# Three joints of a two-stage kernel overlapped, its first pass put in another step order, and the first gates computed inside the attention pass

## The chip, the cores and the metric

The kernel runs on eight cores of one Trainium2 chip. Every core works on one image of its own, and no core waits for another. The metric is device time in microseconds (us) of the slowest core. All data is float32. Each engine of a core (TensorE or PE, VectorE or DVE, ScalarE or ACT, GpSimd or POOL, and SyncE or SP, which issues the transfers) runs a program of its own; they meet through semaphores.

## The reference

Per image: a deformable convolution, an attention in which every channel of a token is a row, and a mixture of eight experts of which each token takes two. Cut to what matters:

```python
y = x + dcnv3(layer_norm(x))                    # 56 x 56 x 64, 16 groups, 3 x 3 taps, bilinear samples
                                                # dcnv3 ends with out @ out_w.T + out_b
x = y + (gelu(layer_norm(y) @ fc1_w.T + fc1_b) @ fc2_w.T + fc2_b)      # 64 -> 256 -> 64
t = tokens(x)                                   # 3136 tokens of 64 channels
n = layer_norm(t)
Q, K, V = n @ Wq + bq, n @ Wk + bk, n @ Wv + bv
t = t + softmax(Q[i] K[j] / 8) @ V              # a 64 x 64 matrix per token
n = layer_norm(t)
cw = two largest of softmax(n @ gate_w + gate_b), the others 0
t = t + sum over e of cw[e] * (gelu(n @ W1[e] + b1[e]) @ W2[e] + b2[e])
```

## The kernel before

The kernel has two stages, written as two blocks. A block ends with a barrier: all engines finish before any starts on the next.

**The convolution stage** (lines 186 to 975) samples. It leaves the sampled values of the last of its tiles in SBUF (samp, last sum on POOL, L886); SP stores them to DRAM (store_samples, L411) and loads them back as tokens on 128 partitions (s_in, load_samples, L405). Both stand at the end of SP's program in this stage, so the barrier waits for them.

**The token stage** (from L976) has three parts.

The *first pass* takes the tokens in seven blocks b: six of 512 tokens (128 partitions by 4 columns) and a last one of 64. A step t of the loop does a different part for each of several blocks. The parts of a block, in the order in which they depend on each other:

- samp_transposes(b) on PE (tile tr_s), samp_copy on ACT, out_projection on PE (tile tm, from w_out); first_sum on DVE (L1559) adds the input, to which POOL has added a bias (bias_x, L1737).
- norm_first("h", b) on DVE (L1527 to L1535, five operations), the power -0.5 on POOL (rstd, L1732), bias_u on POOL (L1744), norm_second on DVE (xn, L1553), h_transposes on PE (tr_h), h_copy on ACT, fc1 on PE (fc_a), gelus on ACT (g), fc2 on PE (a second tile, also printed as tm, from w_fc), second_sum on DVE (L1566).
- norm_first and norm_second of kind "n" in the same way, n_transposes on PE (tr_n), nt_copy on ACT (nt). project(0) on PE makes kq_ps from nt; prepare(0) on ACT and DVE and diagonal(0) on POOL (qd, L1752) make the first operands of the attention.

Each of tr_s, tr_h, tr_n, both tm, fc_a exists once. So fc2(b) waits for gelus(b) and for second_sum(b-1), out_projection(b) for first_sum(b-1), and fc1(b) for gelus(b-1). In step t PE does these in this order:

```python
h_transposes(t - 2); samp_transposes(t); out_projection(t - 1)
n_transposes(t - 5); fc1(t - 2); fc2(t - 3)
```

DVE does first_sum(t-1), norm_first("h", t-1), second_sum(t-4), norm_first("n", t-4), norm_second("h", t-1), norm_second("n", t-4). project(0) stands after the steps of t = 10.

The *attention* goes over 49 units n of 64 tokens in groups q of four: scores (s_ps) on PE, exps on ACT, sums (a_ps) on PE, collect (y, nd) and once per group attend (rden, att, u) on DVE, permute (mix_ps) on PE, one diagonal(q) on POOL.

The *mixture* goes over the blocks c and experts e. For a block: norm of kind "c" (DVE, POOL), c_transposes and gate on PE (misc), c_copy (nt_c) and gate_exp (ge) on ACT, gate_first (L1618 to L1636) and gate_second (L1642 to L1654) on DVE, gate_transposes on PE, gate_copies (g_rows) on ACT; SP sends the gates to DRAM (g_dram, L1147) and loads each of them back on 128 partitions (gates, L1142). hidden (fc_c) on PE, a Gelu on ACT (he), gated on DVE (he times gates, L1664) and expert (moe_ps) on PE follow. The loop starts at c = -1, a round in which only the gates of block 0 are made.

All PE operations have line L1167 or L1172 and all ACT operations L1396, since helpers issue them; they are told apart by tile.

Of the kernel before, what the change touches and what calls it, by code (L numbers as in the profile page):

```python
# [12 lines left out]
ALU = mybir.AluOpType  # L13
# [123 lines left out]
class TokenInputs:  # L137


    def __init__(self, nc, ctx, sem):  # L140
        def sb(name, shape):
            return ctx.enter_context(nc.sbuf_tensor(name, shape, F32))

        self.ident = sb("ident", [128, 128])
        self.w_out = sb("w_out", [TP, TP])
        self.vec2 = sb("vec2", [TP, 2])
        self.w_fc1 = sb("w_fc1", [TP, HID])
        self.w_fc1b = sb("w_fc1b", [HID // 2, 2])
# [10 lines left out]
        self.samp_stored = sem("samp_stored")  # L159

# [21 lines left out]
def of_tile(v, b):  # L182

    m, start = rows_of(b), first_column(b) * TP
    return v[start:start + m * columns(b)].rearrange("(l p) c -> p l c", p=m)


def conv_stage(nc, d, samp_dram, px_dram, sem, tokens_in):
    with ExitStack() as ctx:
# [37 lines left out]
        samp = sb("samp", [LT, 2, NLT, C])  # L227
# [19 lines left out]
        s_zero = sem("zeroed")  # L247
        s_first_tap = sem("first_tap_added")
# [28 lines left out]
        s_add = sem("unit_added")  # L277
# [74 lines left out]
        def _(sp):  # L352
# [44 lines left out]
            def token_end(b):  # L397
                return first_column(b) * TP + rows_of(b) * columns(b)

            def load_samples(done, before):  # L400

                for b in range(NTB):
                    if block_start(before) < token_end(b) <= block_start(done):
                        m, first = rows_of(b), first_column(b)
                        sp.dma_start(tokens_in.s_in[0:m, first:first + columns(b)], of_tile(samp_dram, b)).then_inc(tokens_in.samp_loaded[b], 16)  # L405

            def store_samples(t):

                sp.wait_ge(s_add, (t + 1) * G)
                m = tile_tokens(t)  # L410
                sp.dma_start(samp_dram[block_start(t):block_start(t + 1)].rearrange("(l p) c -> p l c", p=m),  # L411
                             samp[0:m, t % 2, 0:tiles(t)]).then_inc(s_store, 16)

            for u in range(GROUPS):
# [262 lines left out]
        def _(dve):  # L677
# [116 lines left out]
            V.memset(samp[:], 0.0).then_inc(s_store, 16)  # L794
            statistics(0)
# [53 lines left out]
        def _(pool):  # L849
# [77 lines left out]

            for v in (xpad, px_raw, py_raw, ml, py):
# [11 lines left out]
            for t in range(NBLK):  # L940
                for g in range(G):
# [13 lines left out]
                    for i in range(first, min(first + TAPS_PER_GROUP, len(pool_taps))):  # L955
                        add_tap(i)
            collect(GROUPS - 1, tile_number(NBLK - 1, G, 0) + 2)


def token_stage(nc, d, samp_dram, g_dram, out, sem, tokens_in):  # L960
    with ExitStack() as ctx:
# [16 lines left out]
        ones = sb("ones", [1, TP])  # L978
        half_power = sb("half_power", [TP, NT])
# [69 lines left out]
        s_init = sem("token_zeroed")  # L1049
# [4 lines left out]
        s_xb = sem("x_biased")  # L1054
# [58 lines left out]
        MEMSETS = 6  # L1113
# [4 lines left out]
        T_AT, L_AT, O_AT, W_AT = 0, 1, 4, 5  # L1118

# [10 lines left out]
        def _(sp):  # L1130
            for dst, name in LATE:
# [33 lines left out]
        def _(pe):  # L1165
# [183 lines left out]
            pe.wait_ge(s_init, MEMSETS)  # L1349
            for t in range(NTB + 5):  # L1350
                if 0 <= t - 2 < NTB:
                    h_transposes(t - 2)
                if t < NTB:
                    samp_transposes(t)
                if 0 <= t - 1 < NTB:
                    out_projection(t - 1)
                if 0 <= t - 5 < NTB:
                    n_transposes(t - 5)
                if 0 <= t - 2 < NTB:
                    fc1(t - 2)  # L1360
                if 0 <= t - 3 < NTB:
                    fc2(t - 3)
                if t == NTB + 3:
                    project(0)
            for n in range(NU):
# [6 lines left out]
                if k == 2 and q >= 1:  # L1372
                    permute(q - 1)
            sums(NU - 1)
            permute(NG - 2)
            permute(NG - 1)
            for c in range(-1, NTB + 1):
                for e in range(E):
                    k = c * E + e
                    if 0 <= c < NTB and e % 2 == 0:  # L1380
# [13 lines left out]
        def _(act):  # L1394
# [86 lines left out]
            act.wait_ge(s_init, MEMSETS)  # L1481
# [9 lines left out]
            act.wait_ge(s_late, LATE_CONSTS)  # L1491
            prepare(0)
# [6 lines left out]
            for c in range(-1, NTB + 1):  # L1499
# [13 lines left out]
        def _(dve):  # L1513
# [55 lines left out]
            def prepare(q):  # L1569
# [13 lines left out]
                V.tensor_tensor(zq[:, 0:n], m_a[:, 0:n], m_b[:, 0:n], ALU.min).then_inc(s_pr, 1)  # L1583

# [90 lines left out]
            V.memset(ones[:], 1.0).then_inc(s_init, 1)  # L1675
            V.memset(half_power[:], -0.5).then_inc(s_init, 1)
            V.memset(vst[:], 0.0).then_inc(s_init, 1)
            V.memset(g_w[:], 0.0).then_inc(s_init, 1)
            V.memset(x_in[UT:TP, NCOL - 1], 0.0).then_inc(s_init, 1)
            V.memset(s_in[UT:TP, NCOL - 1], 0.0).then_inc(s_init, 1)  # L1680
            dve.wait_ge(s_init, MEMSETS)
            for h in range(2):
                V.memset(vst[h * C:(h + 1) * C, :, :, h, :, 1], 1.0).then_inc(s_init, 1)
            for t in range(1, NTB + 4):
# [3 lines left out]
                if t >= 4:  # L1688
# [4 lines left out]
                if t >= 4:  # L1693
                    norm_second("n", t - 4)
            dve.wait_ge(s_late, LATE_CONSTS)
            prepare(0)
# [8 lines left out]
            norm_first("c", 0)  # L1705
            norm_second("c", 0)
# [3 lines left out]
            for c in range(-1, NTB + 1):  # L1710
# [17 lines left out]
        def _(pool):  # L1728
# [5 lines left out]
            def bias_x(b):  # L1734
                n, first = columns(b), first_column(b)
                pool.wait_ge(s_x[b], 16)
                nc.gpsimd.tensor_tensor(x_in[:, first:first + n], x_in[:, first:first + n],  # L1737
                                        bias_rows[:, 0:1].to_broadcast([TP, n, C]), ALU.add).then_inc(s_xb, 1)

# [16 lines left out]
            pool.wait_ge(s_init, MEMSETS)  # L1756
            pool.wait_ge(s_const, CONSTS)
            for b in range(2):
                bias_x(b)
            for k, (kind, b) in enumerate(NORMS):  # L1760
                if (kind, b) == ("c", 0):
                    pool.wait_ge(s_late, LATE_CONSTS)
                    for q in range(NG):
                        diagonal(q)
                rstd(k, columns(b))
                if (kind, b) == ("n", 3):
                    pool.wait_ge(s_rs, k + 1)
                    nc.gpsimd.memset(nt[C:C + 1], 1.0).then_inc(s_ones, 1)
                    pool.wait_ge(s_ones, 1)
# [75 lines left out]
```

## Time and profile before

| what | value |
|---|---|
| time, median of 3 runs (lowest, highest) | 1353.29 us (1352.7, 1355.2) |
| the profiled execution, its time | 1355.15 us |
| its span, first to last instruction of the slowest core (core 4) | 1353.4 us |
| spans of the eight cores | 1341.8 to 1353.4 us |
| mean granted TensorE clock of the cores | 0.958 to 0.966 |
| busy: PE, DVE, ACT, POOL | 1206.9, 1138.8, 1040.8, 705.2 us |

A row of the timeline gives the start in us, the duration in us, the engine, the line, the operation, out<-in, shape and count; in brackets stands how long the engine was idle before it and what ended that. A clock of 1.00 is TensorE at 2.4 GHz, 0.50 at 1.2 GHz. Names lose their buffer numbers.

### The profile page before, as it was taken

The numbers are of one execution on the slowest core, as the hardware profiler recorded it, in microseconds if no ns is written. First come the engines' busy times: TensorE is split into PE (matmuls) and PEld (weight loads), VectorE is DVE, ScalarE is ACT, GpSimd is POOL, SyncE is SP. The second block draws the span as 40 slices with busy tenths as digits, with TensorE's granted clock in tenths as the row PEclk, the third lists the DMA queues.
The fourth block names the chain that finished last, engine by engine and source line by source line (L and its number), as shares of the span: only waits on it lengthen the run. The fifth ranks groups of instructions, "written<-read, shape, count | busy, mean of one in ns | idle before, by whom it ended". The sixth has DMA issues, their size and how long they took to land. (4 is left out here: it accounts for less than half of the span.)

```text
span 1353.4 us, 26003 instructions; the slowest of 8 cores (1341.8 to 1353.4 us)
## 1 busy us (share of the span) xinstructions
PE 1206.9 (89%) x9169; PEld 990.8 (73%) x9169; DVE 1138.8 (84%) x4087; ACT 1040.8 (77%) x1087; POOL 705.2 (52%) x871
## 2 busy tenths in 40 slices
PE   5798889898999899999989999999859699995998
PEld 3788889888889898888989998899847333332344
DVE  7699998999989999999999999999846387876763
ACT  3799898898888888889889799999623577773554
POOL 2899987777777754554454455555334232320000
PEclk9999999999999999999999999999966699996998
DMA  1898999887988888899878799999510000001344
GB/s 39 195 226 215 232 239 229 217 225 215 229 221 224 218 220 226 208 228 229 236 214 217 194 242 222 226 235 236 127 32 1 1 1 1 1 1 63 131 135 139
DMA packets 67995, 226.31 MB, mean 167 GB/s; under 512 B 24193, under 2 KB 26331, under 8 KB 67859
## 3 DMA queue, kind: packets, MB, share of 16 engines
q1 hardware_dynamic: 67864, 224.64, 65.6%
q8 instruction: 73, 1.20, 0.4%
q14 instruction: 58, 0.48, 0.1%
HBM read 221.09 MB, written 3.53 MB: 166 GB/s over the span
## 5 line engine op out<-in xcount | busy, mean ns | idle before, releaser
L507 PE MATMUL t_ps<-tab,hx 112*124 112x116 f32 (+1 forms) x7200 | 843.5, 277 | 67.7 <-DVE acc L832 52.2
L507 PEld LDWEIGHTS t_ps<-tab,hx 112*124 112x124 f32 (+1 forms) x7200 | 813.0, 190 | 106.4 <-DVE acc L832 85.1
L832 DVE CUSTOM_DVE_ANT_0 t_ps<-t_ps,hy 124x261 f32<-124x261 f32 (+1 forms) x1600 | 637.3, 461 | 58.5 <-PE t_ps L507 57.9
L616 ACT ACTIVATE ab<-ab,hat_bias 112x1488 f32<-112x1488 f32 (+1 forms) x336 | 459.6, 1405 | 43.2 <-DMA ab<-px_dram 42.2
L873 POOL TENSOR_TENSOR dy<-iota_y,py 128x522 f32<-128x522 f32 x224 | 221.0, 987 | 300.8 <-DVE hx L789 300.7
L832 DVE DVE_READ_ACCUMULATOR2_ANT acc<- 124x1 f32 (+1 forms) x1600 | 225.1, 141 | 0.0
L897 POOL TENSOR_TENSOR hy<-dy,mask 128x522 f32<-128x522 f32 x224 | 213.5, 974 | 10.7 <-ACT dy L610 7.7
L789 DVE TENSOR_SCALAR hx<-ab 112x1488 f32<-112x1488 f32 (+1 forms) x224 | 209.1, 933 | 10.0 <-ACT ab L616 9.9
L624 ACT ACTIVATE hx<-ab 112x1488 f32<-112x1488 f32 (+1 forms) x112 | 147.0, 1312 | 15.2 <-PE t_ps L507 14.9
L1396 ACT ACTIVATE e<-s_ps 128x1024 f32<-128x1024 f32 x98 | 95.0, 1021 | 42.2 <-PE s_ps L1167 42.1
L606 ACT ACTIVATE dy<-dy 128x1044 f32<-128x1044 f32 (+1 forms) x112 | 108.6, 970 | 18.4 <-POOL dy L873 18.4
L610 ACT ACTIVATE dy<-dy 128x1044 f32<-128x1044 f32 (+1 forms) x112 | 109.9, 981 | 3.6
L1752 POOL TENSOR_TENSOR qd<-zq,slot 128x512 f32<-128x512 f32 x49 | 49.6, 1042 | 113.2 <-DVE zq L1583 113.2
L1167 PE MATMUL s_ps<-qd,kst 32*128 32x512 f32 x392 | 75.8, 659 | 14.5 <-POOL qd L1752 13.1
L1732 POOL TENSOR_TENSOR stat<-stat,half_power 128x4 f32<-128x4 f32 (+1 forms) x21 | 20.7, 983 | 126.7 <-DVE stat L1535 126.7
L925 POOL TENSOR_TENSOR x<-x,tap_product 64x224 f32<-64x224 f32 x96 | 66.5, 693 | 7.5
L1167 PEld LDWEIGHTS s_ps<-qd,kst 32*128 32x128 f32 x392 | 23.2, 188 | 60.1 <-issue 35.9
L1396 ACT ACTIVATE he<-fc_c,w_1b 128x512 f32<-128x512 f32 (+1 forms) x56 | 34.1, 638 | 39.8 <-PE fc_c L1167 39.7
L1664 DVE TENSOR_TENSOR he<-he,gates 128x512 f32<-128x512 f32 (+1 forms) x56 | 33.6, 631 | 34.9 <-ACT he L1396 21.7
L922 POOL TENSOR_TENSOR tap_product<-xpad,dw_taps 64x224 f32<-64x224 f32 x96 | 59.6, 621 | 4.0
L1589 DVE TENSOR_TENSOR y<-a_ps,slot 128x512 f32<-128x512 f32 x49 | 33.7, 688 | 28.1 <-PE a_ps L1167 28.1
L1593 DVE TENSOR_REDUCE nd<-y 128x64 f32<-128x512 f32 x49 | 52.0, 1061 | 1.7
(162 smaller groups left out, 918.0 us busy)
## 6 DMA issues: line engine op xcount, KB each, us to landing
ab<-px_dram SPq DMA_DIRECT2D x192, 651.0 KB, 6.9
ab<-px_dram SPq DMA_DIRECT2D x144, 504.0 KB, 7.4
gates<-g_dram SPq DMA_DIRECT2D x28, 512.0 KB, 6.0
px_dram<-px_raw SPq DMA_DIRECT2D x4, 279.0 KB
x_in<-in_x_dram SPq DMA_DIRECT2D x6, 128.0 KB, 8.6
s_in<-samp_dram SPq DMA_DIRECT2D x6, 128.0 KB, 7.7
out_dram<-o_sb SPq DMA_DIRECT2D x6, 128.0 KB, 6.0
px_dram<-px_raw SPq DMA_DIRECT2D x3, 216.0 KB
```

Of the source, the lines that this page charges most:

```text
L507: i = nc.tensor.matmul(t_ps[0:m, n % 2, p, 0:YC], hx[:, g % 2, first:first + m], tab[:, g * YC:(g + 1) * YC], start=True, stop=True)
L606: nc.scalar.activation(dy_of(u), dy_of(u), ACT.Abs).then_inc(s_da, 1)
L610: nc.scalar.activation(dy_of(u), dy_of(u), ACT.Relu, scale=-1.0, bias=1.0).then_inc(s_dr, 1)
L616: nc.scalar.activation(v, v, ACT.Abs, bias=hat_bias[:, 0:1]).then_inc(s_ab, 1)
L624: nc.scalar.activation(third(hx, u, 2), third(ab, u, 2), ACT.Relu, scale=-1.0, bias=1.0).then_inc(s_hxa, 1)
L789: V.tensor_scalar(third(hx, u, k), third(ab, u, k), 1.0, 0.0, ALU.subtract, ALU.min).then_inc(s_hx, 1)
L832: i = V.tensor_tensor_reduce(out=tv, in0=tv, in1=hy[0:m, g % 2, l], scale=1.0, scalar=0.0, op0=ALU.mult, op1=ALU.add, accum_out=acc[0:m, g ...
L873: i = Q.tensor_tensor(dy_of(u)[:, at], iota_y[0:LT, :].unsqueeze(1).unsqueeze(1).to_broadcast([LT, n, P, RY]), of_block(py, u)[:, at], ALU ...
L897: i = Q.tensor_tensor(hy[:, u % 2, at], dy_of(u)[:, at], of_block(mask, u)[:, at], ALU.mult)
L925: Q.tensor_tensor(dst, dst, over_tokens(vec[:, 2:3]) if k == 0 else product, ALU.add).then_inc(s_tap, 1)
L1167: return nc.tensor.matmul(dst, lhs, rhs, start=start, stop=stop, **kw)
L1396: return nc.scalar.activation(dst, src, f, **kw)
```

## The change

Four things change.

1. **Convolution to token stage.** The last store and load of samples move from the end of the convolution's SP program to the start of the token stage's; the load of the earlier tiles goes one tile earlier. The seven bias_x additions move from POOL's token program into its convolution program (tile t = 4, one in each even group). Three small memsets move to the start of the convolution; the memsets of vst and g_w go behind DVE's step t = 2; one is dropped. The memset of nt's row of ones (L1768) moves from the middle of the pass to the start of POOL's token program. ACT begins with an operation on a scratch tile (unread) that loads the Gelu table.
2. **First pass.** PE's and DVE's steps are written in another order. project(0) comes two steps earlier, prepare(0) ahead of the last two blocks; the first diagonals move from POOL to DVE.
3. **Attention to mixture.** norm("c", 0), c_transposes(0), gate(0), gate_first(0) and gate_second(0) go into the last units of the attention (T_UNIT = 45, L_UNIT = 46); hidden(0, 0) and gate_transposes(0) go ahead of the last permute; norm("c", 1) follows the last attend; the loop starts at c = 0.
4. POOL makes diagonals 1 to 11 ahead of the rstd of ("c", 0), and the last one behind it.

```diff
@@ conv_stage, SP
-            sp.wait_ge(s_store, 16 * NBLK)
-            load_samples(NBLK - 1, NBLK - 2)
-            store_samples(NBLK - 1)
-            sp.wait_ge(s_store, 16 * (NBLK + 1))
-            load_samples(NBLK, NBLK - 1)
@@ token_stage, SP
-            for dst, name in LATE:
+            store_samples(sp, samp_dram, tokens_in, NBLK - 1)
+            for dst, name in LATE[:4]:
+                sp.dma_start(flat(dst[:]), d[name]).then_inc(s_late, 16)
+            sp.wait_ge(tokens_in.samp_stored, 16 * (NBLK + 1))
+            load_samples(sp, samp_dram, tokens_in, NBLK)
+            for dst, name in LATE[4:]:
@@ PE
+                if 0 <= t - 1 < NTB:
+                    out_projection(t - 1)
+                if t < NTB:
+                    samp_transposes(t)
                 if 0 <= t - 2 < NTB:
                     h_transposes(t - 2)
-                if t < NTB:
-                    samp_transposes(t)
-                if 0 <= t - 1 < NTB:
-                    out_projection(t - 1)
+                if 0 <= t - 3 < NTB:
+                    fc2(t - 3)
+                if 0 <= t - 2 < NTB:
+                    fc1(t - 2)
                 if 0 <= t - 5 < NTB:
                     n_transposes(t - 5)
-                if 0 <= t - 2 < NTB:
-                    fc1(t - 2)
-                if 0 <= t - 3 < NTB:
-                    fc2(t - 3)
-                if t == NTB + 3:
+                if t == NTB + 1:
                     project(0)
...
+                if n == T_UNIT:
+                    c_transposes(0)
+                if n == L_UNIT:
+                    gate(0)
             sums(NU - 1)
             permute(NG - 2)
+            hidden(0, 0)
+            gate_transposes(0)
             permute(NG - 1)
-            for c in range(-1, NTB + 1):
+            for c in range(NTB + 1):
@@ ACT
+            A(unread[:], half_power[:, 0:1], ACT.Gelu)
...
+                if t == NTB + 1:
+                    A(unread[:], half_power[:, 0:1], ACT.Exp)
+                if t == NTB + 1:
+                    act.wait_ge(s_late, LATE_CONSTS)
+                    prepare(0)
...
+                if n == T_UNIT:
+                    c_copy(0)
+                if n == L_UNIT + 1:
+                    gate_exp(0)
+            A(unread[:], half_power[:, 0:1], ACT.Gelu)
+            gate_copies(0)
@@ DVE
-                if t >= 4:
+                if 0 <= t - 5 < NTB - 1:
+                    norm_second("n", t - 5)
+                if 0 <= t - 4 < NTB:
                     second_sum(t - 4)
                     norm_first("n", t - 4)
                 if t - 1 < NTB:
                     norm_second("h", t - 1)
-                if t >= 4:
-                    norm_second("n", t - 4)
+                if t - 4 == NTB - 1:
+                    norm_second("n", NTB - 1)
+                if t == 2:
+                    zeros_and_ones()
+                if t == NTB + 2:
+                    dve.wait_ge(s_late, LATE_CONSTS)
+                    prepare(0)
+                    first_diagonals()
...
+                if n == L_UNIT + 1:
+                    gate_first(0)
+                if n == L_UNIT + 2:
+                    gate_second(0)
                 if n:
                     collect(n - 1)
...
+                if n == T_UNIT - 3:
+                    norm_first("c", 0)
+                if n == T_UNIT - 2:
+                    norm_second("c", 0)
             collect(NU - 1)
             attend(NG - 2)
             attend(NG - 1)
+            norm_first("c", 1)
+            norm_second("c", 1)
@@ POOL
-            pool.wait_ge(s_init, MEMSETS)
             pool.wait_ge(s_const, CONSTS)
-            for b in range(2):
-                bias_x(b)
+            pool.wait_ge(s_init, EARLY_MEMSETS)
+            nc.gpsimd.memset(nt[C:C + 1], 1.0).then_inc(s_ones, 1)
```

PE, one full step of the first pass before (the two tiles printed tm are out_projection, from w_out, and fc2, from w_fc):

```order
L1167 MATMUL tr_h<-ident,xn 128x128 x2
L1167 MATMUL tr_s<-ident,s_in 128x128 x2
L1167 MATMUL tm<-w_out,samp_t 128x128 x2
L1167 MATMUL tr_n<-ident,xn 64x128
L1172 MATMUL tr_n<-ident,xn 64x128 x3
L1167 MATMUL fc_a<-h_t,w_fc 128x256 x4
L1167 MATMUL tm<-w_fc,g 128x64 x8
```

The same step in the change:

```order
L1192 MATMUL tm<-w_out,samp_t 128x128 x2
L1192 MATMUL tr_s<-ident,s_in 128x128 x2
L1192 MATMUL tr_h<-ident,xn 128x128 x2
L1192 MATMUL tm<-w_fc,g 128x64 x8
L1192 MATMUL fc_a<-h_t,w_fc 128x256 x4
L1192 MATMUL tr_n<-ident,xn 64x128
L1197 MATMUL tr_n<-ident,xn 64x128 x3
```

fc2 went from the end of a step to its middle, ahead of fc1, the n transposes and the next step's out_projection.

DVE at the end of the pass in the change (L1615 to L1624 is prepare(0), L1630 the first diagonals, L1594 xn, L1607 second_sum; before, prepare(0) followed the last xn and the diagonals were POOL's):

```order
L1615 TENSOR_REDUCE k_ext<-kq 128x4
L1616 TENSOR_REDUCE k_ext<-kq 128x4
L1618 TENSOR_SCALAR k_cut<-k_ext,split 128x8
L1620 TENSOR_TENSOR m_a<-kq,k_cut 128x256
L1621 TENSOR_TENSOR m_b<-kq,k_cut 128x256
L1624 TENSOR_TENSOR zq<-m_a,m_b 128x256
L1630 TENSOR_TENSOR qd<-zq,slot 128x512 x4
L1594 TENSOR_TENSOR xn<-xc,stat 128x256
L1607 TENSOR_TENSOR u<-ub,tm 128x64
```

Two xn, a second_sum and the last norm now stand behind prepare(0) and four diagonals.

ACT at the end of the attention in the change (e are the exps of the units, two each; before, nt_c, ge and g_rows all stood behind the last e):

```order
L1427 ACTIVATE e<-s_ps 128x1024 x2
L1427 ACTIVATE nt_c<-misc 128x256
L1427 ACTIVATE e<-s_ps 128x1024 x4
L1427 ACTIVATE ge<-gl 128x32
L1427 ACTIVATE e<-s_ps 128x1024 x2
L1427 ACT_TABLE_LOAD
L1427 ACTIVATE unread<-half_power 128x1
L1427 ACTIVATE g_rows<-misc 32x128
L1427 ACTIVATE he<-fc_c,w_1b 128x512
```

nt_c and ge went in among the last units' exps; g_rows, which SP's store of the gates waits for, stands behind the last of them.

## Rows read from the trace of the kernel before

**Rows 1.** Windows of core 4: busy PE, PEld, DVE, ACT, POOL (instructions), clock, DMA.
```profile
1000.00:1025.00 25.00, 20.96 (x114) 17.50 (x114) 14.77 (x35) 7.65 (x13) 10.16 (x13) 0.73 0.00 1
1025.00:1050.00 25.00, 23.09 (x110) 18.05 (x110) 15.92 (x41) 8.87 (x14) 11.93 (x9) 0.64 0.00 1
1050.00:1075.00 25.00, 14.65 (x59) 7.26 (x59) 7.94 (x24) 11.02 (x19) 7.53 (x8) 0.54 0.00 1
```

**Rows 2.** Timeline where the convolution ends and the token stage starts.
```profile
979.47 0.38 SPq L411 DMA_DIRECT2D samp_dram<-samp  x1
...
981.30 0.92 SPq L405 DMA_DIRECT2D s_in<-samp_dram  x2
...
982.97 0.36 SPq L1132 DMA_DIRECT2D lower<-in_c_lower_dram  x1
...
983.38 0.91 DVE L1677 MEMSET vst<- 128x1024 f32 x1 [0.16 <-issue]
...
984.69 1.19 PE L1167 MATMUL tr_s<-ident,s_in 128*128 128x128 f32 x4 [7.31 <-DVE s_in L1680]
...
988.61 0.42 DVE L1559 TENSOR_TENSOR u<-x_in,tm 128x256 f32<-128x256 f32 x1 [3.25 <-PE tm L1167]
```

**Rows 3.** Timeline of the first pass: pieces of a step on POOL, DVE, PE, ACT.
```profile
991.14 1.03 POOL L1732 TENSOR_TENSOR stat<-stat,half_power 128x4 f32<-128x4 f32 x1 [5.07 <-DVE stat L1535]
...
992.21 0.94 DVE L1553 TENSOR_TENSOR xn<-xc,stat 128x256 f32<-128x256 f32 x1 [1.14 <-POOL stat L1732]
...
1018.25 1.06 PE L1167 MATMUL tm<-w_out,samp_t 128*128 128x128 f32 x4
...
1020.63 1.63 PE L1167 MATMUL fc_a<-h_t,w_fc 64*128 64x256 f32 x8
...
1022.27 1.97 PE L1167 MATMUL tm<-w_fc,g 128*128 128x64 f32 x16
...
1025.96 0.71 PE L1167 MATMUL tm<-w_out,samp_t 128*128 128x128 f32 x4
...
1027.41 1.14 PE L1167 MATMUL fc_a<-h_t,w_fc 64*128 64x256 f32 x8
...
1035.48 2.08 PE L1167 MATMUL fc_a<-h_t,w_fc 64*128 64x256 f32 x8
...
1037.67 1.26 ACT L1396 ACTIVATE g<-fc_a,w_fc1b 128x512 f32<-128x512 f32 x2 [1.06 <-PE fc_a L1167]
...
1044.07 3.67 PE L1167 MATMUL tm<-w_fc,g 128*128 128x64 f32 x16
```

**Rows 4.** Timeline of the end of the first pass.
```profile
1039.16 5.43 POOL L1768 MEMSET nt<- 1x6400 f32 x1
...
1049.18 1.02 ACT L1396 ACTIVATE nt<-tr_n 64x1024 f32<-64x1024 f32 x1 [4.32 <-PE tr_n L1172]
...
1051.70 0.21 DVE L1566 TENSOR_TENSOR u<-ub,tm 128x64 f32<-128x64 f32 x1
...
1056.80 1.00 ACT L1396 ACTIVATE kst<-kq_ps,split 128x256 f32<-128x256 f32 x2
...
1058.77 1.28 ACT L1396 ACT_TABLE_LOAD   x1
...
1060.85 4.04 POOL L1752 TENSOR_TENSOR qd<-zq,slot 128x512 f32<-128x512 f32 x4 [7.10 <-DVE zq L1583]
...
1064.99 2.09 PE L1167 MATMUL s_ps<-qd,kst 32*128 32x512 f32 x8 [8.51 <-POOL qd L1752]
```

**Rows 5.** Timeline from the attention to the mixture.
```profile
1236.63 0.43 DVE L1553 TENSOR_TENSOR xn<-xc,stat 128x256 f32<-128x256 f32 x1 [1.12 <-POOL stat L1732]
...
1241.01 0.63 PE L1167 MATMUL misc<-ident,g_w 128*32 128x128 f32 x2 [5.83 <-DVE g_w L1654]
...
1243.59 1.22 PE L1167 MATMUL misc<-ident,xn 128*128 128x128 f32 x4
...
1248.41 0.69 DVE L1664 TENSOR_TENSOR he<-he,gates 128x512 f32<-128x512 f32 x1 [5.55 <-DMA gates<-g_dram]
```

More of the change, by code:

```diff
@@ L185, in of_tile, with token_end, load_samples, store_samples @@
     return v[start:start + m * columns(b)].rearrange("(l p) c -> p l c", p=m)
+def token_end(b):
+    return first_column(b) * TP + rows_of(b) * columns(b)
+def load_samples(sp, samp_dram, tokens_in, done):
+    for b in range(NTB):
+        if block_start(done - 1) < token_end(b) <= block_start(done):
+            m, first = rows_of(b), first_column(b)
+            sp.dma_start(tokens_in.s_in[0:m, first:first + columns(b)], of_tile(samp_dram, b)).then_inc(tokens_in.samp_loaded[b], 16)
+def store_samples(sp, samp_dram, tokens_in, t):
+    sp.wait_ge(tokens_in.sums_collected, (t + 1) * G)
+    m = tile_tokens(t)
+    sp.dma_start(samp_dram[block_start(t):block_start(t + 1)].rearrange("(l p) c -> p l c", p=m),
+                 tokens_in.samp[0:m, t % 2, 0:tiles(t)]).then_inc(tokens_in.samp_stored, 16)
 def conv_stage(nc, d, samp_dram, px_dram, sem, tokens_in):
@@ L1118, in token_stage @@
         T_AT, L_AT, O_AT, W_AT = 0, 1, 4, 5
+        T_UNIT, L_UNIT = NU - 4, NU - 3
         def pairs(c):
@@ L1498, in _ @@
                     prepare(q + 1)
-            for c in range(-1, NTB + 1):
+                if n == T_UNIT:
[4 more added lines that the diff above has]
+            gate_copies(0)
+            for c in range(NTB + 1):
                 for e in range(E):
@@ L1583, in prepare, with first_diagonals @@
                 V.tensor_tensor(zq[:, 0:n], m_a[:, 0:n], m_b[:, 0:n], ALU.min).then_inc(s_pr, 1)
+            def first_diagonals():
+                dve.wait_ge(s_pr, PRS)
+                for k in range(GU):
+                    i = V.tensor_tensor(qd[:, 0, k], zq[:, k].unsqueeze(1).to_broadcast([TP, 8, C]),
+                                        slot[:, 0].unsqueeze(2).to_broadcast([TP, 8, C]), ALU.mult)
+                i.then_inc(s_qd, 1)
             def collect(n):
@@ L1673, in finish, with zeros_and_ones @@
                 V.tensor_tensor(o_sb[:, c % 2, 0:n], u[:, first:first + n], out_ps[:, 0:n * C].rearrange("p (l c) -> p l c", c=C), ALU.add).then_inc(s_o, 1)
[L1675 to L1684, printed above, removed]
+            def zeros_and_ones():
+                V.memset(vst[:], 0.0).then_inc(s_init, 1)
+                V.memset(g_w[:], 0.0).then_inc(s_init, 1)
+                dve.wait_ge(s_init, EARLY_MEMSETS + 2)
+                for h in range(2):
+                    V.memset(vst[h * C:(h + 1) * C, :, :, h, :, 1], 1.0).then_inc(s_init, 1)
+            for t in range(1, NTB + 5):
                 if t - 1 < NTB:
@@ L1709, in _ @@
             attend(NG - 1)
-            for c in range(-1, NTB + 1):
+            norm_first("c", 1)
+            norm_second("c", 1)
+            for c in range(NTB + 1):
                 for e in range(E):
@@ L1762, in _ @@
                     pool.wait_ge(s_late, LATE_CONSTS)
-                    for q in range(NG):
+                    for q in range(1, NG - 1):
                         diagonal(q)
                 rstd(k, columns(b))
[L1766 to L1769, printed above, removed]
+                if (kind, b) == ("c", 0):
+                    diagonal(NG - 1)
                 if kind == "h":
                     bias_u(b)
-                    if b + 2 < NTB:
-                        bias_x(b + 2)
 def build(nc, d, out):
```

69 lines of the change are left out of this document (33 added, 36 removed).

## The prediction

> **What bounds the kernel now.** I read the windows first. In the first pass of the token stage no engine is full: from 1000 to 1050 PE is busy 44 of 50 us, but at a granted clock of 0.73 and 0.64, and from 1050 to 1075 it is busy 14.7 of 25 at 0.54 [rows 1]. Part of the pass thus runs at 1.2 GHz and part at 2.4 GHz, and PE's busy time is long because of it. The timeline then shows chains instead of a bound engine, at three places. At the first joint SP's store and load hold the block's barrier: the store is issued at 979.47, the load is through at 982.22, the next stage's first instructions come 0.75 later, and PE still waits for DVE's memsets until 984.69 [rows 2]. The first sum of the pass (F0) starts at 988.61. At the end of the pass PE waits 8.51 before the first scores at 1064.99, a time in which ACT loads a table and POOL makes four diagonals [rows 4]. At the third joint PE waits 5.83 for the gates on DVE, and DVE then 5.55 for the gates' way through DRAM [rows 5]. The attention between these places is not touched but for its last units, so a gain is read as two numbers: how much earlier the first scores come, and how much shorter the way is from the first scores to the first gated expert (1248.41).
>
> **Joint 1.** Without SP's wait the barrier needs what it needed before, 0.75 after the last sum, so the new stage starts at about 980.2 (the store was issued at 979.47; SP's part is no longer in it). The store takes as long as before, and its reload is only of the last tokens. No memset stands before PE, so samp_transposes(0) goes at 980.3 rather than 984.69. ACT's Gelu load of 1.28 [rows 4], with its small operation, ends at about 981.7 and is a little later than the transposes; after it come samp_copy and out_projection(0), now ahead of samp_transposes(1). F0 is then 983.35: **5.3 earlier**. What is moved into the convolution (seven additions on POOL, three memsets) I cost at nothing: POOL is busy half of the span and waits there for DVE in each group; without that cover it would be some 6.6 us, seven times the 0.94 of an addition-like operation of that shape [rows 3]. The memset of 5.43 now stands ahead of POOL's first rstd [rows 4]: from 980.2 it ends at 985.65, and the first variance is there 2.53 after F0 [rows 2, 3], at 985.9. It is just hidden; each us by which F0 comes earlier still is lost to it.
>
> **First steps.** From first_sum to rstd it is 2.53, rstd 1.03, and xn takes 0.94 beside POOL's addition [rows 3]; the next first_sum follows at once, since out_projection now stands at the head of the step. F1 = 983.35 + 4.55 = 987.9. F2 comes after the moved memsets (0.91 for vst [rows 2], 1.75 with the others): 994.15. F3 waits for fc1(0), its Gelu, fc2(0) and fc1(1): 998.65 with PE at 2.4 GHz, 1001.25 at 1.2 GHz.
>
> **The loop of the new order.** From the fourth step on, fc2(t-3) stands ahead of fc1, n_transposes and the next out_projection, and it waits for second_sum(t-4) to leave the one tm tile, while second_sum stands on DVE behind norm_first("h", t-1), which stands behind first_sum(t-1). That closes a loop: first_sum to norm_first's end 2.5, xn of n 0.45 (an estimate from xsq's like shape; alone it takes about half of the 0.94), second_sum 0.42, then fc2, fc1, n_transposes and out_projection, and the next first_sum 0.1 later. At 1.2 GHz: 3.4 + 3.67 + 2.08 + 2.38 (from 1018.25 to 1020.63) = **11.5**. At 2.4 GHz: 3.4 + 1.97 + 1.14 + 1.45 (from 1025.96 to 1027.41) + 0.1 = **8.1** [rows 3]. The steps of before took 7.2 to 8.6. So the step itself gets no shorter; what is gained is that project(0) stands two steps earlier. F3 to F4 has no n part yet (6.6 or 9.65). F6 = 998.65 + 6.6 + 8.1 + 8.05 = 1021.4, or 1001.25 + 9.65 + 11.5 + 11.1 = 1033.5.
>
> **The tail, from F6 to the first scores.** The path is: to second_sum(3) 2.0; fc2(4) 3.67; fc1(5) 2.08; n_transposes(2) 1.4; nt_copy 1.02 and the two gelus 1.26; fc2(5) 3.67; fc1(6), half as long, 1.2; n_transposes(3) 1.4; nt_copy 1.02; gelus(6) 0.6; the Exp load 1.28 and its operation 0.2; kst, kq and DVE's prepare, 4.05 from 1056.80 to 1060.85; the diagonals, 4 x 0.69 by the one DVE operation of that shape that multiplies in SBUF [rows 5] instead of POOL's 4.04; xn(n, 5) 0.45; the short last norm 2.3 (from 1051.70); the last transposes and nt_copy 1.1 [rows 3, 4]. That is 31.4, with 0.65 for waits between engines 32.05. With PE at 2.4 GHz the PE parts fall by 5.75: 26.3. The first scores are at 1047.7 (PE at 2.4 GHz all through) or 1065.6 (at 1.2 GHz all through).
>
> Between these I choose by the clock of before: from 1000 to the first scores the granted clock averages 0.65 [rows 1], so 30% at the upper level. 1065.6 - 0.30 x 17.9 = 1060.2, a gain of **4.8** over 1064.99. The new order makes PE wait in each step as the old one did, so I see no ground for another clock, but both ends stay for the range.
>
> The Trainium skill ("ScalarE: Activation LUTs", What ACT_TABLE_LOAD costs) puts 1.38 us of drain beside a load of 1.28. The load at 1058.77 lay beside DVE's work and shows no drain; with it the first scores would be about 1.4 later, 1061.6.
>
> **Joint 3.** Before: xn("c", 1) at 1236.63, then DVE's work on the gates, the gate transposes at 1241.01, the store, the load, the first gated expert at 1248.41 [rows 5]. In the change the gates of block 0 are worked out among the last units, and only their way through DRAM (about 7 from the transposes on) stands behind the last exps. Transposes now go at about 1231, so the gates would land near 1238.5. By then another chain is later: xn("c", 1), c_transposes(1), its copy, gate(1), hidden(0, 1), which stands ahead of expert(0) on PE. In the trace it takes 4.8 from 1243.59 on, up to the gated expert. xn("c", 1) stays near 1236.6: DVE loses the gate work ahead of the transposes (4.4, from 1236.63 to 1241.01) but the same work now delays the last collects, and the norm of block 0 delays one attend by about 1.6. So expert(0) can go at 1236.6 + 0.4 + 4.8 + 1, near 1242.9 where it was 1248.4: **5.5**. Bounds: 3, if all the moved DVE work delays the last collects; 8, if the gates' way through DRAM ends last. I take the middle one, since the chain's pieces have rows of their own. POOL's diagonals and rstd are in another order only where POOL is idle.
>
> **The sum.** 4.8 + 5.5 = 10.3. On the profiled execution (span 1353.4, with 1.75 around it 1355.15) that is 1344.9. The median of before, 1353.29, lies 1.86 below the profiled execution, and the forecast for a median is 1353.29 - 10.3 = **1343.0**.
>
> **Rivals.**
> - *The pass at the upper clock* (20%). The pieces run back to back more often, PE keeps 2.4 GHz, and the first scores come at 1047.7: 17.3 + 5.5, **1330.5**. For it: the stretch with the denser PE work had the higher clock [rows 1]. Against it: the loop leaves PE waiting 3.4 in each step.
> - *The pass at the lower clock* (18%). First scores at 1065.6, and only joint 3 counts: 1353.29 + 0.6 - 5.5 = **1348.4**. For it: the clock was lowest where PE waited most, and the new order concentrates waits in one place.
> - *Joint 3 gives nothing* (9%): the change does not do what it says there. The gates' store is issued by SP only after g_rows, which stands behind the last exps on ACT; if DVE's moved work delays the last units by what it saves, only 4.8 are left: **1348.5**.
> - *Slower, through the new loop* (5%). DVE's part of the loop grows. The xn of 0.94 at 992.21 was beside POOL's addition [rows 3], and in the new order DVE works on two other blocks whenever POOL runs the two rstd of a step (1.03 each): up to 2.06 in each of three steps and, at half, in the two after them, some 7 to 8 in all; I take 7, with PE at the lower clock. First scores at 1072.6, joint 3 gives 5.5: **1355.4**. It decides once a step takes over about 13 us.
> The Trainium skill ("SBUF — State Buffer", Who interferes with whom) says that a DVE instruction with two SBUF inputs and a GpSimd instruction that reads SBUF exclude each other. The trace agrees, with 0.94 for xn; by that page alone the last rival would be the forecast.
>
> **How the numbers follow.** The forecast has 48%. The range runs from the upper-clock case, 1330.5, to 1350, which takes in the lower clock and the empty joint 3 with a smaller share of the other term. About 0.2%, 2.7 us, can be told from no change. Faster by more than that: the forecast, the upper clock, and nearly all of the lower clock and the empty joint, 0.87. Within: 0.08, where two of the poor ends meet. Slower: 0.05.
>
> **What the changed profile would show.** F0 near 983.4; a step of 8 to 11.5 us with fc2 waiting for u from second_sum; the clock of the pass near 0.65; first scores near 1060, with DVE's xn ahead of them instead of POOL's qd; expert(0) some 178 after the first scores (before 183.4), PE released by he and not by the gates. I am wrong if first_sums follow each other at under 7 us (then the loop is not the limit), if fc2's wait is for g, or if the gates land last.

## The result, and the profile after

The change takes **1343.91 us** (median of 4 runs, 1343.0 to 1345.29) where the kernel before takes 1352.99 on the same chip: 0.9931 of it, 95% interval 0.9914 to 0.9949, 9.1 us less. The forecast was 10.3 us less. The profiled execution took 1344.34; its spans are 1335.1 to 1342.6 us, and the slowest core is now core 2. The rows below are of core 4, as those of before were.

The windows of core 4, the columns as in [rows 1]:

```profile
1000.00:1025.00 25.00, 20.30 (x93) 16.21 (x93) 11.73 (x31) 4.88 (x9) 7.54 (x7) 0.64 0.00 1
1025.00:1050.00 25.00, 20.13 (x85) 15.62 (x84) 11.03 (x34) 10.99 (x19) 4.00 (x5) 0.57 0.00 1
1050.00:1075.00 25.00, 19.96 (x99) 7.69 (x99) 12.05 (x25) 13.69 (x19) 4.59 (x5) 0.68 0.00 1
```

The granted clock of the pass is not higher than before, and no engine became full. The timeline of core 4 at the three joints and in one step of the pass (the load of a table, unread and kst are ACT's; the first u is first_sum, the second second_sum):

```profile
976.06 0.22 POOL L894 TENSOR_TENSOR samp<-acc,zeros 128x16 f32<-128x16 f32 x1 [6.09 <-DVE acc L840]
976.60 0.38 SPq L209 DMA_DIRECT2D samp_dram<-samp  x1
...
976.66 5.42 POOL L1813 MEMSET nt<- 1x6400 f32 x1 [0.38 <-POOLq L214]
...
976.78 0.68 PE L1192 MATMUL tr_s<-ident,s_in 128*128 128x128 f32 x4 [2.56 <-PEq L214]
...
979.73 0.42 DVE L1600 TENSOR_TENSOR u<-x_in,tm 128x256 f32<-128x256 f32 x1 [3.81 <-PE tm L1192]
...
982.34 1.03 POOL L1793 TENSOR_TENSOR stat<-stat,half_power 128x4 f32<-128x4 f32 x1 [0.25 <-DVE stat L1576]
...
1004.88 0.42 DVE L1600 TENSOR_TENSOR u<-x_in,tm 128x256 f32<-128x256 f32 x1 [4.20 <-PE tm L1192]
...
1007.57 0.41 DVE L1607 TENSOR_TENSOR u<-ub,tm 128x256 f32<-128x256 f32 x1
...
1008.13 3.65 PE L1192 MATMUL tm<-w_fc,g 128*128 128x64 f32 x16 [2.40 <-DVE u L1607]
...
1011.70 2.08 PE L1192 MATMUL fc_a<-h_t,w_fc 64*128 64x256 f32 x8
1013.71 0.69 PE L1192 MATMUL tr_n<-ident,xn 128*64 128x128 f32 x2
...
1015.61 0.42 DVE L1600 TENSOR_TENSOR u<-x_in,tm 128x256 f32<-128x256 f32 x1 [4.85 <-PE tm L1192]
...
1045.04 1.28 ACT L1427 ACT_TABLE_LOAD   x1
...
1046.33 0.20 ACT L1427 ACTIVATE unread<-half_power 128x1 f32<-128x1 f32 x1
...
1046.44 1.00 ACT L1427 ACTIVATE kst<-kq_ps,split 128x256 f32<-128x256 f32 x2
...
1050.40 2.50 DVE L1630 TENSOR_TENSOR qd<-zq,slot 128x512 f32<-128x512 f32 x4
...
1053.28 0.69 PE L1192 MATMUL tr_n<-ident,xn 128*64 128x128 f32 x2 [5.12 <-DVE xn L1594]
...
1057.17 2.09 PE L1192 MATMUL s_ps<-qd,kst 32*128 32x512 f32 x8 [0.56 <-ACT nt L1427]
...
1231.27 0.43 DVE L1594 TENSOR_TENSOR xn<-xc,stat 128x256 f32<-128x256 f32 x1 [1.12 <-POOL stat L1793]
...
1231.74 1.22 PE L1192 MATMUL misc<-ident,xn 128*128 128x128 f32 x4 [4.60 <-DVE xn L1594]
...
1234.40 2.08 PE L1192 MATMUL fc_c<-nt_c,w 64*128 64x256 f32 x8
1234.66 0.69 DVE L1713 TENSOR_TENSOR he<-he,gates 128x512 f32<-128x512 f32 x1 [1.06 <-DMA gates<-g_dram]
...
1236.41 1.96 PE L1192 MATMUL moe_ps<-gt_f,w_2b 8*64 8x512 f32 x2
```

Four things are to be seen. The first sum of the pass starts 3.67 after the convolution's last sum (976.06 to 979.73). One step takes 10.73 (1004.88 to 1015.61), and in it PE waits 2.40 for second_sum before fc2. The 8.51 that PE waited for POOL's diagonals [rows 4] is gone, but in the last 9 us before the first scores PE waits 5.12 for xn of block 5, which stands on DVE behind prepare(0) and the diagonals, then 1.20 and 0.56 for ACT's copies to nt. At the third joint PE waits 4.60 for xn of block 1, and hidden(0, 1) stands ahead of the first expert product, which starts as soon as that is done; the gated input (he, from 1234.66 to 1235.35) is ready 1.06 before it.

The table gives means over the eight cores, read from the starts in each core's timeline: from the convolution's last sum to the first first_sum (F0), the three first and the three last steps of the pass (F0 to F3, F3 to F6), the tail (F6 to the first scores), the four together (last sum to the first scores), and from there to the first expert product.

| kernel | time | to F0 | F0 to F3 | F3 to F6 | tail | to first scores | scores to expert |
|---|---|---|---|---|---|---|---|
| before | 1352.99 | 9.4 | 21.8 | 23.2 | 30.1 | 84.5 | 184.0 |
| the change | 1343.91 | 3.6 | 15.5 | 29.9 | 30.7 | 79.7 | 180.3 |
| e1, pass as before | 1343.17 | 4.6 | 21.7 | 23.3 | 29.1 | 78.7 | 179.4 |
| e2, fc2 behind fc1 | 1323.39 | 3.6 | 15.6 | 17.3 | 22.4 | 58.8 | 180.4 |
| e3, two tm tiles | 1329.27 | 3.7 | 15.4 | 17.1 | 28.9 | 65.1 | 180.3 |
| e4, Exp load later | 1341.75 | 3.7 | 15.4 | 28.5 | 28.5 | 76.1 | 179.8 |
| e5, idle products | 1336.88 | 3.6 | 15.4 | 21.9 | 31.0 | 71.9 | 180.6 |
| e6, joint 1 alone | 1347.47 | 4.4 | 21.8 | 23.0 | 29.7 | 78.9 | 184.3 |
| e7, hidden(0, 1) early | 1341.41 | 3.5 | 15.5 | 29.0 | 30.2 | 78.2 | 178.5 |
| e8, tail rebuilt | 1321.70 | 3.6 | 15.5 | 18.2 | 21.7 | 59.1 | 179.1 |
| e9, e2 + e4 + e7 | 1322.02 | 3.6 | 15.9 | 17.8 | 22.2 | 59.5 | 179.1 |
| e10, e9 and idle products | 1320.35 | 3.6 | 15.9 | 17.8 | 20.7 | 58.1 | 176.4 |
| e11, idle products from the start | 1318.91 | 3.7 | 15.4 | 17.3 | 20.7 | 57.0 | 177.0 |

### The profile page after: what moved, and what is told of

Read it like the earlier page. It is cut to its first block and busy times, and to the rows that moved or that the text cites. A ratio compares the mean times of both kernels' runs of the same rounds, so it can differ in the third digit from the quotient of the medians.

```text
span 1342.6 us, 26006 instructions; the slowest of 8 cores (1335.1 to 1342.6 us)
## 1 busy us (share of the span) xinstructions
PE 1208.8 (90%) x9169; PEld 992.2 (74%) x9169; DVE 1138.0 (85%) x4090; ACT 1038.5 (77%) x1090; POOL 700.9 (52%) x867
## 5 line engine op out<-in xcount | busy, mean ns | idle before, releaser
L840 DVE CUSTOM_DVE_ANT_0 t_ps<-t_ps,hy 124x261 f32<-124x261 f32 (+1 forms) x1600 | 637.0, 460 | 58.1 <-PE t_ps L512 57.6
L1807 POOL TENSOR_TENSOR qd<-zq,slot 128x512 f32<-128x512 f32 x45 | 45.5, 1042 | 108.1 <-DVE zq L1624 108.1
L1192 PEld LDWEIGHTS s_ps<-qd,kst 32*128 32x128 f32 x392 | 23.2, 191 | 51.6 <-issue 27.7
L1638 DVE TENSOR_TENSOR y<-a_ps,slot 128x512 f32<-128x512 f32 x49 | 33.7, 687 | 28.5 <-PE a_ps L1192 28.5
L1192 PE MATMUL a_ps<-e,vst 128*32 128x512 f32 x392 | 54.1, 625 | 0.3 <-issue 0.3
```

Of the source, the lines that this page charges most:

```text
L840: i = V.tensor_tensor_reduce(out=tv, in0=tv, in1=hy[0:m, g % 2, l], scale=1.0, scalar=0.0, op0=ALU.mult, op1=ALU.add, accum_out=acc[0:m, g ...
L1192: return nc.tensor.matmul(dst, lhs, rhs, start=start, stop=stop, **kw)
```

## The experiments

**What each part is worth.** e1 undoes the second part of the change alone. The block says it in short; DVE's steps go back to their old order as well:

```diff
-    op(t-1); tr_s(t); h_tr(t-2); fc2(t-3); fc1(t-2); n_tr(t-5)      # PE, a step
+    h_tr(t-2); tr_s(t); op(t-1); n_tr(t-5); fc1(t-2); fc2(t-3)
-    project(0) at t == NTB + 1; prepare(0) inside the pass; first_diagonals() on DVE
+    project(0) at t == NTB + 3; prepare(0) behind the pass; diagonal(0) on POOL
```

> The change with its second part undone: PE's and DVE's steps, project(0), prepare(0) and the first diagonals stand as in the kernel before; the other two joints stay. My theory after the two traces: the new order of the pass gave nothing (from the first sum of the pass to the first scores it is 76.2 us on the mean of the cores in the change and 75.2 before), the whole gain ahead of the attention is the joint's. Then from the convolution's last sum to the first scores this takes 79.7 +- 1.5 (79.7 in the change, 84.5 before), and the time is 1344 +- 1.5. Rival, that the early project(0) and the diagonals on VectorE are worth what I forecast, some 4 or 5 us: 84 and 1348.

It took 1343.17 (1340.85 to 1344.41), 0.992 of before (0.9906 to 0.9934): the same as the change. The new order of the pass, the early project(0) and the diagonals on DVE together gave nothing. What the first three steps gain (F0 to F3 15.5 against 21.7), the steps F3 to F6 lose (29.9 against 23.3), and the tail is no shorter (30.7 against 29.1).

e6 undoes the third joint as well, with POOL's order there, so only the first is left (in short):

```diff
-    c_transposes(0), gate(0), c_copy(0), gate_exp(0), norm("c", 0), gate_first(0), gate_second(0) in units 42 to 48
-    hidden(0, 0), gate_transposes(0) ahead of permute(NG - 1); norm("c", 1) behind the last attend
+    all of them as in the kernel before, in the round c == -1
```

> Only the first joint of the change: the pass and the third joint as before. From the convolution's last sum to the first scores 78.7 on the mean of the cores, as in the run with the pass undone; from the first scores to the first expert product 184.0 as before (180.3 in the change). Time: 1343.2 of that run plus 3.7 to 5.5, so 1347 to 1348.5. Against the kernel before this is what joint 1 is worth alone, 5 to 7. Rival, that the slowest core's end of the convolution (979 to 980 in the trace of before, 976 to 977 in all since) belongs to joint 1 too, by the earlier loads of samples: then 1345 or less.

1347.47 (1346.33 to 1348.65), 0.9946 of before (0.9933 to 0.9959), where 1354.53 is before on its chip. Joint 1 is worth 7.1 by the medians and 5.7 by the traces (84.5 to 78.9); joint 3 is e6 less e1, 4.3 by the medians (3.6 if each is set against before on its own chip) and 5.0 by the traces (184.3 to 179.4). The rival falls: its 1345 or less did not come, and the convolution's end lies between 974.0 and 979.9 in the trace of before and between 974.2 and 978.5 here, and differs from core to core in each run.

**The loop.** e2 moves one line of PE's step, e3 keeps the order and gives fc2 a second tile (both in short):

```diff
# e2
-    h_tr(t-2); fc2(t-3); fc1(t-2); n_tr(t-5)
+    h_tr(t-2); fc1(t-2); n_tr(t-5); fc2(t-3)
# e3
+    tm3 = pa.enter_context(nc.psum_tensor("tm3", [128, 2, NT, C], F32))
+    def tm_of(b): return tm3 if b in (1, 3) else tm2
-    wait(pe, s_u2, b)
+    wait(pe, s_u2, b - 1 if b < 5 else b)
```

> The change with one thing moved: in PE's step fc2(t-3) goes behind fc1(t-2) and n_transposes(t-5), so that these two run while fc2 waits for second_sum. Loop theory: the loop falls from 11.4 to 8.1 at 1.2 GHz, and PE's own 9.8 or, at 2.4 GHz, DVE's 6.2 becomes the bound: the three long steps (9.8, 10.7, 11.0 on core 4) come down to 6.5 to 9.8, and the first scores come 4 to 9 us earlier; time 1335 to 1340. Clock rival: the steps are long because PE runs at 1.2 GHz and not because of the wait; steps stay over 9.5 and the time within 2 us of the change.

> The change with a second PSUM tile for fc2 of blocks 1 and 3 (a bank that is free in the pass), so that fc2 of blocks 1 to 4 waits for the second_sum two blocks back; the order of the steps is kept. Loop theory: fc2 no longer waits for u, its 2.3 us of wait per step go, and the first scores come 4 to 8 us earlier (time 1336 to 1340). If DVE's in-order program is the limit (xn of n waits for n_transposes, second_sum stands behind it), the steps keep their length and the time stays within 2 us of the change.

e2 took 1323.39 (1321.01 to 1327.68), 0.9779 of before (0.9759 to 0.9799); e3 1329.27 (1325.6 to 1330.1), 0.9816 (0.9799 to 0.9832). Either way of opening the loop brings the steps to 5.5 to 6.0 on every core. So the loop is the cause of the long steps, and DVE's in-order program is not. But both gained far more than I had said (20.5 and 14.6 where I had written 4 to 9 and 4 to 8). In e2's traces 12.6 of the gain lies in F3 to F6 and 8.4 in the tail (30.7 to 22.4), which I had not counted. e3 has the same short steps, but its tail stays at 28.9, and that is what separates the two. PE and DVE's sums in a step of e2, core 4:

```profile
998.60 0.41 DVE L1600 TENSOR_TENSOR u<-x_in,tm 128x256 f32<-128x256 f32 x1
998.80 0.64 PE L1192 MATMUL tr_h<-ident,xn 128*128 128x128 f32 x4
...
1000.10 1.14 PE L1192 MATMUL fc_a<-h_t,w_fc 64*128 64x256 f32 x8 [0.65 <-ACT h_t L1427]
1001.28 0.42 DVE L1607 TENSOR_TENSOR u<-ub,tm 128x256 f32<-128x256 f32 x1
1001.42 0.43 PE L1192 MATMUL tr_n<-ident,xn 128*64 128x128 f32 x2 [0.19 <-DVE xn L1594]
...
1002.14 1.90 PE L1192 MATMUL tm<-w_fc,g 128*128 128x64 f32 x16
...
1004.57 0.42 DVE L1600 TENSOR_TENSOR u<-x_in,tm 128x256 f32<-128x256 f32 x1
```

fc2 finds u ready (second_sum at 1001.28), fc1 has run in the time of the wait, and fc2 takes 1.90 where it took 3.65. The windows say why, first of the change, then of e2, core 4:

```profile
995.00:1005.00 10.00, 7.75 (x36) 6.57 (x36) 5.45 (x15) 2.34 (x5) 2.87 (x3) 0.66 0.00 0
1005.00:1015.00 10.00, 7.60 (x37) 6.09 (x36) 5.41 (x14) 0.91 (x3) 3.20 (x3) 0.66 0.01 2
```

```profile
995.00:1005.00 10.00, 8.87 (x72) 7.38 (x69) 9.35 (x24) 4.26 (x7) 5.73 (x6) 1.00 0.01 2
1005.00:1015.00 10.00, 8.47 (x52) 6.06 (x53) 9.03 (x27) 3.45 (x6) 4.87 (x7) 0.85 0.00 1
```

In the first ten microseconds PE does twice as many instructions (72 against 36) in little more busy time, at a granted clock of 1.00 against 0.66; in the next ten it does 52 against 37, at 0.85 against 0.66. And DVE is busy 9.35 and 9.03 of 10: at last an engine is nearly full.

**Loop or clock?** e5 leaves the loop closed and fills its wait with products that nobody reads:

```diff
 def fc2(b):
+    if 1 <= b <= 5:
+        for _ in range(8):
+            mm(kq_ps[:, 0, :], ident[:], ident[:])
     wait(pe, s_u2, b)
```

> The change with its order kept and eight idle 128x128 products (into a PSUM bank that nothing reads then) on PE ahead of each wait of fc2(1) to fc2(5) for second_sum: 1.4 us at 2.4 GHz, 2.4 at 1.2 GHz, about the wait's length. It separates the loop from the clock. If the loop costs what it does because PE runs at 1.2 GHz in it, the clock of the pass rises to near 1.00, the loop takes the 8.1 us that I worked out for 2.4 GHz, and the first scores come 6 to 12 us earlier (1332 to 1338). If the wait itself is the cost, the steps stay at 10 to 11 and the time at 1344 or a little more. The run with fc2 behind fc1 had 5.5 to 6.0 per step, so between 8.1 and that is what the loop costs at the upper clock.

1336.88 (1334.8 to 1341.22), 0.9873 of before (0.9855 to 0.989). Windows of e5, core 4:

```profile
995.00:1005.00 10.00, 9.45 (x77) 8.54 (x77) 8.39 (x23) 2.94 (x6) 4.02 (x5) 1.00 0.01 2
1005.00:1015.00 10.00, 9.20 (x75) 7.99 (x76) 7.64 (x19) 2.78 (x5) 4.66 (x5) 1.00 0.00 0
1015.00:1025.00 10.00, 8.30 (x64) 6.28 (x60) 4.65 (x16) 3.40 (x5) 2.59 (x4) 1.00 0.01 3
```

The clock is 1.00 and the last three steps of core 4 are 6.56, 7.52 and 7.83 (the forecast's loop at 2.4 GHz: 6.6, 8.1, 8.05); in the change they are 9.75, 10.73 and 10.97 (at 1.2 GHz: 9.65, 11.5, 11.1). So of the 12.6 us that e2 takes from F3 to F6 (29.9 to 17.3), the clock alone is 8.0 (29.9 to 21.9) and the closed loop at the upper clock 4.6. Work that is of no use made the kernel 7 us faster.

This split holds for the steps alone. The tail of e5, idle products included, is not shorter (31.0 against 30.7). In e2 it takes 25.6 on cores 1 and 4, whose granted clock there is 0.59 and 0.60, and 21.3 on the other six, at 0.81 to 0.87; in the change it takes 29.4 to 31.5, at 0.50 to 0.60. So some 4 to 5 of the 8.4 come with the new place of fc2 at nearly the same clock; the rest is on the six cores that have the higher one.

**Single edits on the path.** e4 swaps ACT's dummy Exp and prepare(0), so that the load stands behind kst, kq and vst; e7 moves hidden(0, 1):

```diff
# e4
-    A(unread, half_power, ACT.Exp); prepare(0)
+    prepare(0); A(unread, half_power, ACT.Exp)
# e7
     permute(NG - 1)
+    hidden(0, 1)
     for c in range(NTB + 1):
-        if 0 <= c < NTB and e % 2 == 0 and k:
+        if 0 <= c < NTB and e % 2 == 0 and k > 2:
```

> The change with ACT's early load of the Exp table (1.28 and an operation of 0.2) moved behind the copies kst, kq and vst of prepare(0). On the path theory (kq to prepare to diagonals to the last norm ends the pass) all of the 1.5 us is on the path: the first scores come 1.5 earlier, 1342.4. If the last blocks' fc2 and norm end the pass instead, nothing changes: 1343.9.

> The change with hidden(0, 1) ahead of the mixture's loop, where PE waits 4.6 us for xn of block 1. If the PE chain sets expert(0), as I forecast (1236.41 against the first gated product at 1234.66 on core 4), the first expert comes 1.7 earlier, and the time is 1342.2. If the gates' way through DRAM or gated sets it, nothing: 1343.9.

e4: 1341.75 (1341.05 to 1342.71), 0.9914 (0.99 to 0.9927). The load was on the path: the tail is 28.5, against 30.7 in the change and 30.2 in e7, whose pass is the change's. The time fell by 2.2 against the expected 1.5, but the steps of this run happened to be shorter too (28.5 against 29.9), so the 1.5 is not measured by itself. e7: 1341.41 (1340.22 to 1342.64), 0.9902 (0.9886 to 0.9917), and from the first scores to the first expert product 178.5 against 180.3, 1.8 less where 1.7 was expected. PE's own chain, not the gates, set the first expert: from xn of block 1 to it takes 3.4 on the mean of the cores instead of 5.1, and it now follows the end of the gated product (he) by 0.1. The rest of the 2.5 in the medians is not the edit's: the first scores came 1.5 earlier in this trace with the same pass.

**Putting it together.** e8 is e2 with project(0) and prepare(0) moved earlier, the first diagonals back on POOL, and e7's edit; e9 is e2, e4 and e7; e10 adds idle products to e9, and e11 more of them (in short):

```diff
# e8, ahead of e7's edit
+    project_k(0) at t == NTB - 1, project_v(0) at t == NTB + 1          # PE
+    prepare_k(0) at t == NTB, prepare_v(0) and the Exp load at NTB + 1   # ACT
+    prepare(0) at t == NTB + 1 on DVE; diagonal(0) on POOL ahead of rstd("n", 5)
# e10 (and e11: four ahead of h_tr in t = 1 to 4, two ahead of every fc1)
+    if 5 <= t <= NTB + 1: two idle products ahead of fc1(t - 2)
+    if t >= NTB + 3: fourteen, then four, ahead of n_tr(t - 5)
```

> Built on the run with fc2 behind fc1 and n_transposes: the k and q part of project(0) goes to the step of t = 6, its V part behind fc2(5), the copies kst and kq one step earlier, prepare(0) on DVE behind norm_first of n(4), the first diagonals back on POOL ahead of the rstd of n(5), the Exp load behind the vst copies, and hidden(0, 1) ahead of the mixture's loop. By the rows of that run the first scores come 4 to 5 earlier and the first expert 1.7 earlier again: 1316 to 1318 against its 1323.4. Rival: PE's extra work in the pass lowers nothing but lengthens the DVE-bound steps, 1321 or more.

> The three single edits that gained, together: fc2 behind fc1 and n_transposes, the Exp load behind kst, kq and vst, hidden(0, 1) ahead of the mixture's loop; nothing else is moved. If they add, as their places are apart (steps, end of the pass, third joint): 1323.4 - 2.2 - 2.5 = 1318.7. Rival, that what the pass gives is lost again to a clock that falls earlier in the tail, as in the run with the early project(0): 1321 to 1323.

> The same three edits and idle products on PE at the waits of the pass's second half: two ahead of each fc1 from t = 5 to 8, fourteen ahead of the n transposes of block 5 and four ahead of those of block 6. In the run with fc2 moved, two of eight cores (1 and 4) fell to 1.2 GHz at fc1(5) and had their first scores 62.0 after the convolution's last sum, the other six 57.6; the slowest cores of that run are these two. If the clock is what they lost, all eight cores take 57 or less here, the scores start at 2.4 GHz, and the time is 3 to 5 below the run without the idle products (1314 to 1316). If the idle products only delay the transposes, the time is that run's or up to 2 more.

> The run with the three edits and idle products, with idle products in the first steps as well: four ahead of h_transposes in the steps of t = 1 to 4, two ahead of every fc1. In that run core 1 stayed at 1.2 GHz until 1010 (steps of 7.9 and 9.0 where the other seven cores had 4.4 and 5.5) and was the slowest core by 3 us. If the clock rises on all cores before the third step, every core takes 57 to 58 from the convolution's last sum to the first scores, and the time is 1316 to 1318.5. If a core still stays low, or the idle products delay the steps, it is 1320 or more.

e8 took 1321.70 (1320.74 to 1323.84), e9 1322.02 (1320.95 to 1323.9), e10 1320.35 (1319.49 to 1323.62), e11 **1318.91** (1316.65 to 1320.19), 0.9738 of before (0.9723 to 0.9752). None of the four came where I expected it: 1316 to 1318 for e8, 1318.7 for e9, 1314 to 1316 for e10, and e11 lies 0.4 above its 1316 to 1318.5. For e8 and e9 it is the rival's time that came.

e8's rebuilt tail gave nothing: the first scores come 59.1 after the last sum, 58.8 in e2. Its copies kst and kq delay h_copy(6) on ACT; on core 0 PE waits 1.88 for it before fc1(6), and the granted clock is 0.60 from 1020 to 1024, where it was 1.00 until then.

e9's gains did not add. One reason is that the load, on the path in e4, is hardly so in the shorter pass: where steps and clock are alike, the tail takes 21.3 in e2 and 21.1 in e9. Another is the clock of single cores, first core 1, then core 2:

```profile
985.00:1000.00 15.00, 13.53 (x58) 11.04 (x56) 8.59 (x20) 4.32 (x9) 3.42 (x4) 0.50 0.00 0
```

```profile
985.00:1000.00 15.00, 12.20 (x83) 9.95 (x83) 11.71 (x28) 6.30 (x12) 5.17 (x6) 0.89 0.07 24
```

The same program runs at 0.50 on one core and at 0.89 on another; core 1 needed 64.9 to its first scores, core 2 57.4, and the time of the kernel is its slowest core's, here core 1's 1319.7. But core 6, with 59.0 to its first scores, took 1319.1, so this is not the only thing that makes a core slow. In the trace of e10 core 1 was again the one (64.3); in e10's other executions another core was the slowest. e10 also gains behind the pass: on six cores the granted clock of the attention's first 10 us is 1.00, where all cores of e9 had 0.50 to 0.54, and the first scores to the first expert product take 176.4 instead of 179.1. In e11 all eight cores take 56.8 to 57.8 to their first scores. That the last 1.4 us from e10 to e11 come of it is not shown: the two runs' ranges overlap. All of the four are below the change by over 20 us.

## Why the prediction was right, and where it was not

**Joint 1.** Forecast: F0 5.3 earlier. Measured on core 4: from the last sum to F0 9.39 before (979.22 to 988.61) and 3.67 after, 5.7 earlier. POOL's memset ended at 982.08, and rstd followed at 982.34, released by DVE: just hidden, as forecast. The moved additions cost nothing that shows: the convolution's last sum comes at 976.4 before and at 975.8 after, on the mean of the cores.

**First steps.** Forecast 4.55, 6.25 and 4.5 to 7.1; measured 4.54, 6.41 and 4.45.

**The loop.** It closed where the forecast put it, between second_sum and fc2, at the length worked out for 1.2 GHz: 10.73 and 10.97 against 11.5 and 11.1. What the forecast undervalued was the meaning of it. It said that the step gets no shorter; the step got longer by 2.2 us on the mean of the cores (29.9 against 23.2 for three), and this took back what the first three steps had gained (21.8 before, 15.5 after). The step of the forecast that failed here is "what is gained is that project(0) stands two steps earlier": the tail took 30.7 where it took 30.1 before and 29.1 in e1. The forecast's own sum for it, 32.05 at 1.2 GHz, held no gain either. e1 shows the pass worth nothing, e2 that 20 us lay in the place of one line.

**The tail.** F6 to the first scores was 30.6 on core 4 (1026.58 to 1057.17) in a forecast range of 26.3 to 32.05. The first scores came 81.1 after the last sum on core 4, 85.8 before: 4.7 earlier, forecast 4.8. The size is right as the sum of a larger gain (joint 1, 5.7) and a loss: F0 to the first scores on core 4 was 76.4 before, 76.85 in the forecast and 77.4 in the change. In part that is luck. With 30% at the upper level the forecast had 17.1 for F0 to F3, 29.4 for F3 to F6 and 30.3 for the tail; core 4 took 15.4, 31.5 and 30.6, and the misses cancel.

**The clock.** I took the share of the upper level from the trace of before and saw no ground for another. It held roughly: 0.64 and 0.57 in the windows against 0.73 and 0.64, and 0.59 from 1000 to the first scores where the forecast took 0.65. The rival with the upper clock, 1330.5, did not come. e5 shows how far it was right: with the order kept and the clock of the steps at 1.00 the time is 1336.88, and the tail, 26.3 in the rival, stayed at 31.0.

The Trainium skill ("ScalarE: Activation LUTs", What ACT_TABLE_LOAD costs) names a drain of 1.38 us beside the load. No run here shows it: the load at 1045.04 takes 1.28, and the next operation on ACT starts at 1046.33.

**Joint 3.** This term was mis-sized: 5.5 forecast, 3.7 measured from the first scores to the first expert product on the mean of the cores, 3.6 to 5.0 by e6 and e1. The forecast also set the expert product of the change (1242.9) against the gated product of before (1248.41); against the expert product of before (1249.15) its term was 6.2, and core 4 gained 4.9. The chain was the right one (e7). The step that failed is the start of it, "xn stays near 1236.6": counted from the first scores, xn of block 1 came at 171.6 before [rows 4, 5] and at 174.1 after on core 4, at 175.1 on the mean of the cores. The work on block 0 (norm and gates) put among the last units delays those units by more than I had allowed: the last exp ends 158.4 after the first scores before, 158.7 in e6 and 162.1 in e1, which differ by the third joint. From xn on, the chain took 5.1 (1231.27 to 1236.41) where I had 6.2.

**The slower rival.** In the first three steps an xn beside POOL took 0.94, as in the rows of before. In the long steps of core 4 it took 0.42 or 0.43, and POOL's rstd took 1.12 there where others of the pass took 1.01. The longest step of any core was 11.2, under the 13 us from which this rival would have decided.

## What to carry to other kernels

When an engine runs its program in order, put the instruction that waits for another engine behind those that need not wait; here one line's place in the step of a pass over seven blocks was worth 20 us, more than the overlapped joints together (e1, 10.6). A loop that goes through two engines is priced twice, once by its wait (4.6 in the three steps here) and once by the clock that TensorE is granted while it waits (8.0). Ask of each joint which chain ends last after the edit: a load moved ahead to save its wait (Exp) was on the path, and the gates that came early met a product that stood ahead of them.

## What was not expected of the hardware

Eight idle products per step raised the granted clock from 0.66 to 1.00 and took 7 us off the kernel. With the same program, cores of one run stayed at 0.50 or rose to 0.89 in the same 15 us, and differed by 7.5 us at the first scores. Idle products from the first steps on brought all eight cores within 1.0 there, though their spans still lay 8.6 us apart (1308.5 to 1317.1).
